# Cross attention's key weights loaded and split during the second grouped attention, two key products issued at that stage's end

### Which function is being tuned?

```python
x = _layernorm(x + _L0_attn_ref(...)); x = _layernorm(x + _L0_xattn_ref(x, ctx, ...)); x = _layernorm(x + _L0_ffn_ref(x, ...))
x = _layernorm(x + _L1_attn_ref(x, wq, wk, wv, wo))            # stage D: 32 query heads, 8 key heads of 128
x = _layernorm(x + _L1_xattn_ref(x, ctx, Wq, bq, Wk, bk))      # stage E
x = _layernorm(x + _L1_ffn_ref(x, ...))                        # stage F

def _L1_xattn_ref(text, features, Wq, bq, Wk, bk):
    Q = jnp.einsum('btx,dx->btd', text, Wq) + bq
    K = jnp.einsum('bpx,dx->bpd', features, Wk) + bk
    scores = jnp.einsum('btd,bpd->btp', Q, K) * scale
    attn = jax.nn.softmax(scores, axis=-1)
    return jnp.einsum('btp,bpd->btd', attn, features)
```

### Which lines change?

The key weights of E get tensors of their own that are allocated ahead of stage D, with a raw buffer of their own. D's SyncE queue loads their first half at the stage's start and the second half after D's own loads; GpSimd splits both in stage D, after D's first four blocks. TensorE issues key pieces 0 and 1 in D's block, behind the four early transposes, into the two halves of bankO. Stage E begins its pieces at number 2, and its raw buffers are loaded ahead with the query weights, so that GpSimd splits six blocks there and not eight.

```diff
     def grouped_attention(..., following, ahead=False):
...
+                    if ahead:
+                        load_context_keys(sp, 0)
                     run(sp, load, load)
+                    if ahead:
+                        load_context_keys(sp, 1)
                     load_ahead(sp, w_low, (first + NPAIR) * len(TURN_BLOCKS), *following)
...
                         if name == "k":
                             nc.gpsimd.memset(kt[:], 0.0).then_inc(padded, 1)
+                    if ahead:
+                        split_context_keys(pool)
...
                     run(pe, start, turn)
                     ln_tensor(pe, norm + 1, EARLY)
+                    if ahead:
+                        for n in range(2):
+                            context_keys(pe, n, bankO[:, n, :])
...
+    kmem = ExitStack()
+    wk2 = [sb(kmem, f"Ewk{i}", [P, KC, KC, P], F32R) for i in range(2)]
+    wk2_raw = sb(kmem, "Ewkraw", [P, BLK])
+
+    def load_context_keys(sp, i):
+        sp.wait_ge(ek_low, i)
+        sp.dma_start(wk2_raw[:], io["wk2"][:, i * BLK:(i + 1) * BLK]).then_inc(ek_raw, 16)
+
+    def split_context_keys(pool):
+        for i in range(2):
+            high, low = wk2_block(i)
+            pool.wait_ge(ek_raw, 16 * (i + 1))
+            high_part(high, wk2_raw[:]).then_inc(ek_high, 1)
+            pool.wait_ge(ek_high, i + 1)
+            nc.gpsimd.tensor_tensor(low, wk2_raw[:], f32(high), ALU.subtract).then_inc(ek_low, 1)
+
+    def context_keys(pe, n, bank):
+        m, h = n % KC, n // (2 * KC)
+        pe.wait_ge(ek_low, m // 2 + 1)
+        cols = slice(h * HALF, (h + 1) * HALF)
+        product(bank, [x for k in range(KC) for x in three([w[:, m, k, :] for w in wk2], [s[:, k, cols] for s in cT])]).then_inc(e_ready, 1)
+
-    grouped_attention("D", ..., (raw_of["E"], [(raw[i][:], io["wk2"][:, i * BLK:(i + 1) * BLK]) for i in range(NRAW)]))
+    grouped_attention("D", ..., (raw_of["E"], [(raw[i][:], io["wq2"][:, i * BLK:(i + 1) * BLK]) for i in range(NRAW)]), ahead=True)
...
+        bank_of = lambda n: bankO[:, n, :] if n < 2 else bankA[n % 2][:]
...
-                        if n < 2:
-                            pe.wait_ge(ln_low, 3 * NT + 3 + n)
+                        if n in (2, 3):
+                            pe.wait_ge(ln_low, 3 * NT + 1 + n)
...
-                        if n >= 2:
+                        if n >= 4:
                             pe.wait_ge(q_done, n - 1)
...
-                pieces(0, 1, 2, 3, 4, 5, 6, 7, 8)
+                pieces(2, 3, 4, 5, 6, 7, 8)
```

More of the change, by code:

```diff
@@ L722, in build_program, with grouped_attention @@
     tabled = sem("G_tabled"); flipped = sem("G_flipped"); bounded = sem("G_bounded"); in_bound = sem("G_inbound")
-    def grouped_attention(tag, norm, first, source, rope, following):
+    def grouped_attention(tag, norm, first, source, rope, following, ahead=False):
         w_raw, st, w_high, w_low, padded, a_ready, swapped, roped, turned, qk_done, v_done, \
@@ L1285, in _ @@
                     add(dve, t)
-    grouped_attention("D", 2, NPAIR, xT, False, (raw_of["E"], [(raw[i][:], io["wk2"][:, i * BLK:(i + 1) * BLK]) for i in range(NRAW)]))
+    ek_raw = sem("E_kraw"); ek_high = sem("E_khigh"); ek_low = sem("E_klow"); e_ready = sem("E_aready")
+    kmem = ExitStack()
+    wk2 = [sb(kmem, f"Ewk{i}", [P, KC, KC, P], F32R) for i in range(2)]
+    wk2_raw = sb(kmem, "Ewkraw", [P, BLK])
+    wk2_block = lambda i: [w[:].rearrange("p m k n -> p (m k n)")[:, i * BLK:(i + 1) * BLK] for w in wk2]
+    def load_context_keys(sp, i):
[13 more added lines that the diff above has]
+        product(bank, [x for k in range(KC) for x in three([w[:, m, k, :] for w in wk2], [s[:, k, cols] for s in cT])]).then_inc(e_ready, 1)
+    grouped_attention("D", 2, NPAIR, xT, False, (raw_of["E"], [(raw[i][:], io["wq2"][:, i * BLK:(i + 1) * BLK]) for i in range(NRAW)]), ahead=True)
     w_raw = raw_of["E"]; w_high = sem("E_whigh"); w_low = sem("E_wlow")
-    small = sem("E_small"); a_ready = sem("E_aready"); q_done = sem("E_qdone"); s_ready = sem("E_sready"); st = softmax_stages("E")
+    small = sem("E_small"); q_done = sem("E_qdone"); s_ready = sem("E_sready"); st = softmax_stages("E")
     t_ready = sem("E_tready"); p_high = sem("E_phigh"); p_low = sem("E_plow"); y_ready = sem("E_yready"); y_done = sem("E_ydone")
     with ExitStack() as mem:
-        w2 = [[sb(mem, f"Ew{a}{i}", [P, KC, KC, P], F32R) for i in range(2)] for a in range(2)]
+        wq2 = [sb(mem, f"Ewq{i}", [P, KC, KC, P], F32R) for i in range(2)]
         ft = [sb(mem, f"Eft{i}", [P, NT, D], F32R) for i in range(2)]
@@ L1305, in build_program @@
         blocks = []
-        for a, name in ((1, "wk2"), (0, "wq2")):
-            fl = [w[:].rearrange("p m k n -> p (m k n)") for w in w2[a]]
-            blocks += [(io[name][:, i * BLK:(i + 1) * BLK], P, BLK, [f[:, i * BLK:(i + 1) * BLK] for f in fl]) for i in range(2)]
+        fl = [w[:].rearrange("p m k n -> p (m k n)") for w in wq2]
+        blocks += [(io["wq2"][:, i * BLK:(i + 1) * BLK], P, BLK, [f[:, i * BLK:(i + 1) * BLK] for f in fl]) for i in range(2)]
+        bank_of = lambda n: bankO[:, n, :] if n < 2 else bankA[n % 2][:]
         blocks += [(io["ctx_tok"][:, i * BLK:(i + 1) * BLK], P, BLK, [f[:].rearrange("p t n -> p (t n)")[:, i * BLK:(i + 1) * BLK] for f in ft]) for i in range(4)]
@@ L1327, in pieces @@
                         a, m, h = PIECES[n]
-                        if h == 0 and m % 2 == 0:
-                            pe.wait_ge(w_low, 2 * (1 - a) + m // 2 + 1)
-                        if n < 2:
-                            pe.wait_ge(ln_low, 3 * NT + 3 + n)
+                        if n in (2, 3):
+                            pe.wait_ge(ln_low, 3 * NT + 1 + n)
                         if a == 0:
+                            if h == 0 and m % 2 == 0:
+                                pe.wait_ge(w_low, m // 2 + 1)
                             pe.wait_ge(ln_low, 3 * NT + NT // 2 * (h + 1))
-                        if n >= 2:
+                        if n >= 4:
                             pe.wait_ge(q_done, n - 1)
                         cols = slice(h * HALF, (h + 1) * HALF)
-                        product(bankA[n % 2][:], [x for k in range(KC) for x in three([w[:, m, k, :] for w in w2[a]], [s[:, k, cols] for s in (xT, cT)[a]])]).then_inc(a_ready, 1)
+                        if a:
+                            context_keys(pe, n, bank_of(n))
+                        else:
+                            product(bank_of(n), [x for k in range(KC) for x in three([w[:, m, k, :] for w in wq2], [s[:, k, cols] for s in xT])]).then_inc(e_ready, 1)
                 def scores(u):
@@ L1358, in attend @@
                         if t == 0:
-                            pe.wait_ge(w_low, 8)
+                            pe.wait_ge(w_low, 6)
                         pe.wait_ge(p_low, t // 2 + 1)
@@ L1392, in pieces @@
                         a, m, h = PIECES[n]
-                        act.wait_ge(a_ready, n + 1)
-                        nc.scalar.activation(qk[a][:, m, h * HALF:(h + 1) * HALF], bankA[n % 2][:], ACT.Identity, bias=bias[:, a, m:m + 1]).then_inc(q_done, 1)
+                        act.wait_ge(e_ready, n + 1)
+                        nc.scalar.activation(qk[a][:, m, h * HALF:(h + 1) * HALF], bank_of(n), ACT.Identity, bias=bias[:, a, m:m + 1]).then_inc(q_done, 1)
                 def exp(u):
@@ L1468, in _ @@
                 residual(5, 6, 7)
+    kmem.close()
     cmem.close()
```

### Where does the old version spend its time?

One profiled execution on the slowest core, in us unless ns is written; L12 is line 12 of the kernel. 1 busy time (PEld: TensorE's weight loads), 2 busy tenths in 40 slices (PEclk: granted clock), 3 DMA queues, 4 the chain that ended last, 5 costly groups with the idle time before them and its releaser, 6 DMA issues. The chain is left out here.

```text
span 1654.7 us, 22796 instructions
## 1 busy us (share of the span) xinstructions
PE 1582.0 (96%) x8512; PEld 1270.0 (77%) x8512; DVE 970.2 (59%) x1958; ACT 665.4 (40%) x1218; POOL 178.4 (11%) x134
## 2 busy tenths in 40 slices
PE   7999899999999999998989999999999999889998
PEld 6776777887787778776877788788878877777876
DVE  5998677757765775767424533452553346256655
ACT  4784443434433443434233323332332323346541
POOL 8101400000000000000240000000000000613330
PEclk9999999999999999999999999999999999999999
DMA  5110111101100110100111100110110100202221
GB/s 217 53 40 27 65 36 42 52 1 52 62 16 27 51 44 8 52 26 2 45 53 51 52 26 26 49 52 0 51 63 13 38 14 26 79 10 85 79 83 51
DMA packets 25883, 75.18 MB, mean 45 GB/s; under 512 B 3874, under 2 KB 4610, under 8 KB 25540
## 3 DMA queue, kind: packets, MB, share of 16 engines
q1 hardware_dynamic: 25412, 72.90, 13.1%
q0 software_dynamic: 384, 1.05, 0.2%
HBM read 71.84 MB, written 2.10 MB: 45 GB/s over the span
## 5 line engine op out<-in xcount | busy, mean ns | idle before, releaser
L83 PE MATMUL bankY<-sb_Dwo,sb_DoT 128*128 128x512 f32 x768 | 193.9, 402 | 0.3 <-DVE sb_DoT L1121 0.3
L83 PE MATMUL bankY<-sb_Bwo,sb_BoT 128*128 128x512 f32 x768 | 193.6, 401 | 0.2 <-DVE sb_BoT L1121 0.2
L83 PE MATMUL bankA<-sb_xT,sb_Bwq 128*128 128x512 f32 x768 | 191.6, 399 | 0.0
L83 PE MATMUL bankA<-sb_xT,sb_Dwq 128*128 128x512 f32 x768 | 189.9, 396 | 0.0
L83 PEld LDWEIGHTS bankY<-sb_Dwo,sb_DoT 128*128 128x128 f32 x768 | 141.0, 189 | 42.2 <-issue 13.3
L83 PEld LDWEIGHTS bankY<-sb_Bwo,sb_BoT 128*128 128x128 f32 x768 | 141.0, 189 | 41.9 <-issue 12.9
L83 PEld LDWEIGHTS bankA<-sb_xT,sb_Bwq 128*128 128x128 f32 x768 | 143.4, 190 | 34.3 <-issue 2.7
L83 PEld LDWEIGHTS bankA<-sb_xT,sb_Dwq 128*128 128x128 f32 x768 | 142.2, 188 | 33.9 <-issue 2.7
L1052 DVE TENSOR_TENSOR sb_BqT<-bankA,sb_Btable 128x512 f32<-128x512 f32 x64 | 44.3, 692 | 153.0 <-ACT sb_Bsw L949 153.0
L1088 DVE TENSOR_TENSOR sb_xtok<-sb_xtok,bankY 128x512 f32<-128x512 f32 x128 | 87.1, 681 | 54.6 <-PE bankY L83 54.5
L949 ACT ACTIVATE sb_Bsw<-bankA 64x512 f32<-64x512 f32 x160 | 94.8, 593 | 54.8 <-PE bankA L83 51.6
(11 more groups left out here) (286 smaller groups left out, 2917.8 us busy)
## 6 DMA issues: line engine op xcount, KB each, us to landing
sb_raw<-in_w_attn SPq DMA_DIRECT2D x80, 512.0 KB, 3.4
sb_raw<-in_q_gu SPq DMA_DIRECT2D x22, 256.0 KB, 2.7
sb_raw<-in_q_d SPq DMA_DIRECT2D x11, 256.0 KB, 2.6
sb_raw<-in_wqk SPq DMA_DIRECT2D x8, 256.0 KB, 2.6
sb_rawx<-in_xT SPq DMA_DIRECT2D x4, 512.0 KB, 6.8
sb_raw<-in_ctxT SPq DMA_DIRECT2D x4, 512.0 KB, 6.0
sb_xtok<-in_x_tok SPq DMA_DIRECT2D x1, 2048.0 KB, 12.7
sb_raw<-in_ctx_tok SPq DMA_DIRECT2D x4, 512.0 KB, 3.8
```

The costliest lines, as they stand in the source:

```text
L83: last = nc.tensor.matmul(out, lhs, rhs, start=start and i == 0, stop=stop and i == len(pairs) - 1)
```

### How long did it take before?

| | |
|---|---|
| median of 3 runs | 1655.85 us (1654.79 to 1658.16) |
| the profiled execution | 1656.58 us, span 1654.7 us |
| granted TensorE clock | 0.99 |
| PE busy | 1582.0 us, 96% of the span |
| DVE, ACT, POOL busy | 970.2, 665.4, 178.4 us |

### What was predicted before the run?

TensorE was taken to bound this part, busy 96% of the span. Gaps of 1.80 + 1.70 us less 0.3 us gave 3.2 us, less 0.1 us for small losses: 1655.85 - 3.1 = 1652.75 us, range 1650.9 to 1655.2 us.

### What happened to the run time?

Run time stayed within half a per cent, down by 0.23%.

| | before | after |
|---|---|---|
| median of 14 runs each | 1656.51 us (1654.79 to 1658.74) | 1652.07 us (1650.93 to 1656.62) |
| ratio, 95% interval | | 0.9977 (0.9969 to 0.9985) |
| the profiled execution, span | 1656.58 us, 1654.7 us | 1653.43 us, 1651.6 us |
| PE busy | 1582.0 us | 1578.7 us |

The kernel became faster by 0.23% (0.15% to 0.31%), which is 1656.51 x 0.0023 = 3.8 us (2.5 to 5.1 us). The two medians lie further apart, 1656.51 - 1652.07 = 4.4 us; the means of the 14 runs, 1656.7 and 1652.8 us, lie 3.8 us apart, like the ratio. The difference of the two profiled spans is 1654.7 - 1651.6 = 3.1 us.

What follows compares the result with a forecast made beforehand.

Steps and rivals of the forecast that it cites:

- The gap behind the early transposes: Border of stages D and E: 24 matmuls, 5.6 us, fill TensorE's 1.80 us wait for the layer norm's tail on ScalarE.
- a price of 0.3 us for the border itself: From the last engine's end to the new block's first transposes: 0.3 us that now falls on TensorE.
- The wait for the split weights: Ahead of stage E's first key product: TensorE's 1.70 us wait for GpSimd's split vanishes, as stage D leaves time for it.
- No new wait for the bank that VectorE empties: Piece 2 in stage E: VectorE has read bankA 2.5 us into the block, late transposes take 2.7 us, so no wait.
- The sum: Border of D and E: 1.80 + 1.70 - 0.3 = 3.2 us gain, 3.1 us after 0.1 us off.
- small losses: A deduction of 0.1 us from the 3.2 us gain, tied to no particular place.
- the slower outcome of 1660.5 us: Stage D: key load delays D's own weights by 3.4 us, GpSimd's extra split stretches VectorE's softmax by 4.3 us; slower: chance 0.06.
- A load put too late: Second key load in stage D: follows D's last load, near 1375 us.
- On which side of 0.2%: Whole kernel: gain close to 0.2% (3.3 us); chance 0.43 of faster by over 0.2%, 0.51 of within 0.2%.

### Why was the prediction right, and which of its terms were off?

The main cause: at the border of the grouped attention and the cross attention TensorE, which bounds this part, stood still for two different reasons, and the change took both away. In the traces the stretch from the early transposes to the first query product fell from 18.23 to 14.97 us, by 3.26 us; the forecast was a gain of 3.1 us. The runs gave 3.8 us (2.5 to 5.1 us) in 14 runs, and 3.5 us (2.0 to 5.0 us) when the changed kernel ran again on another occasion; 3.26 us lie in both.

- **The gap behind the early transposes.** Said: 1.80 us of waiting for the layer norm's tail on ScalarE are filled with two key products, at a price of 0.3 us for the border itself. The trace shows 0.32 us idle in place of 1.80 us. With the products put back behind the border and all else kept, the 1.80 us came back and the gain at the border fell to 1.96 us; with one product ahead in place of two, the gap was closed as well and the gain was 3.42 us. So at this border the gap was filled once the work reached past the other engines' end; the second product ahead only made the others wait longer, ScalarE for 4.27 us.
- **The wait for the split weights.** Said: 1.70 us vanish, since GpSimd splits hundreds of microseconds earlier. They did. With only the second half of the key weights split behind the border, TensorE waited 1.79 us again, one product pair later, and 1.38 us of gain were left. The two parts are separate and add up but for 0.08 us, 1.96 + 1.38 us against 3.26 us for both.
- **No new wait for the bank that VectorE empties.** Said: VectorE has read the bank 2.5 us into the new stage, and TensorE's transposes end after 2.7 us. VectorE's first read of that bank ended at 1425.48 us, 1425.48 - 1422.99 = 2.49 us into the stage, but the 2.7 us ran to a modelled end, which the next matmul does not wait for. The first product of the new stage started 1.10 us behind the start of the last transposes, where a product into a bank with no reader started after 0.98 us: about 0.1 us of wait, as far as the traces show; no run tried it alone.
- **The sum.** The same modelled ends made the printed idle times too short: the wait of 1.70 us was worth 1.96 us when taken away, 0.26 us more. 0.1 us was taken off for small losses, a term that no run shows by itself. These errors of 0.1 to 0.3 us have opposite signs, and that the sum came within 0.2 us of the 3.26 us is in part luck. So is the nearness of the time itself, 1652.07 us against the forecast 1652.75 us: that was counted down from 1655.85 us, the median of three runs, where 14 runs of the kernel before gave 1656.51 us.
- **Nothing in the grouped attention is held up.** Said against the slower outcome of 1660.5 us: it took 580.75 us from its first split to the early transposes in the traces of before and after. The first key load left at 835.75 us, and the stage's own next load only at 839.78 us, when its buffer was free; the first key split, from 854.64 us to 859.00 us, fell in 36.73 us in which VectorE had nothing to do.
- **A load put too late.** The second key load was put near 1375 us, read from the row of the load ahead for the next stage, which waits until all of the stage's weights are split. The second key load follows the stage's own last load directly, and left at 1335.22 us. Nothing hung on it, as the product that needs it started at 1425.54 us.
- **On which side of 0.2%.** 0.2% is 3.3 us. The forecast of 3.1 us stood just under that, with the chances nearly even; the measured 0.23% has an interval from 0.15% to 0.31% that holds both sides. The spread of single runs, 1650.93 to 1656.62 us for the kernel after, is wider than the whole gain. One source of it is shown: in two traces of the same kernel, after equal idle times of 3.7 us at an earlier border, TensorE's granted clock from 838 to 850 us was 0.96 in one and 0.74 in the other, and 96 matmuls took 11.64 and 13.61 us. Whether the closed gaps also save such a loss in some runs is open; in the traces of before and after the clock across this border, from 1414 to 1433 us, was 1.00.

### What carries over to other kernels?

At a border that all engines must cross, look at which engine ends last and which bounds the stretch; if they differ, move independent work of the bounding engine ahead of the border, and just as much as reaches past the end of the others. Look for a second wait right behind the first, since preparation that begins only at the border, such as a weight split, can be done in the stage before on an engine that is idle there. Measure such gaps from start to start of the matmuls around them, as a printed idle time rests on modelled ends, and read changes of a few microseconds from the stretch in the trace, as whole-kernel times scatter by more.

### What did the runs show of the hardware?

The clock's return after one and the same idle time differs from run to run: the granted clock of 838 to 850 us was 0.96 and 0.74 in two traces of one kernel, a difference of 2.0 us over the 96 matmuls there. Ahead of the idle time, from 829.5 to 831.5 us, the clock was 1.00 in both (the level of 2.4 GHz). Right behind it, from 835.45 to 838.90 us, it was 0.51 and 0.50 (1.2 GHz). While TensorE worked without a break from 841.0 to 844.5 us it was 1.00 in one trace and 0.52 in the other, and from 844.5 to 850.0 us 1.00 in both. The Trainium skill, "TensorE: Matmul & The Clock Gate", Part 1, says that "the default state is throttled, and activity releases the throttle"; these traces agree, as the transposes behind the idle time took 1.89 and 1.94 us where those ahead of it took 1.04 us, and the clock was back at 1.00 while TensorE was busy.

In the first trace of the change GpSimd's first step on the second half of the key weights took 2.18 us (at 1339.56 us), where the same step on the first half took 1.89 us at 854.64 us. Beside it VectorE ran an operation of 0.42 us (at 1339.57 us) with two operands in SBUF:

```profile
1339.57 0.42 DVE L1092 TENSOR_TENSOR sb_Dsc<-sb_Dsc,sb_Dri 128x256 f32<-128x256 f32 x1
```

The Trainium skill, "SBUF — State Buffer", section "SBUF: two separate sides", says that VectorE and GpSimd share one pair of ports, and that a VectorE operation with two inputs in SBUF and a GpSimd operation that reads SBUF exclude each other there: whichever starts first holds the pair for its whole instruction while the other is blocked. The 0.29 us agree with that, and so do the other traces with this step. Here VectorE's operation began 0.01 us behind GpSimd's step, straight behind another with two operands in SBUF that was still running. With one product ahead it began 0.05 us before the step, which took 2.12 us; with both products behind the border 0.25 us before, and the step took 1.92 us; in the changed kernel run again 0.31 us before, and it took 1.89 us. The more of VectorE's operation was still to come, the longer GpSimd took. It was GpSimd that paid each time: VectorE's operation took 0.42 us in all of them, as in the kernel before. No engine was waiting for GpSimd.
